# Expert transposes spread between products with half-matrix hand-overs, and token tiles kept transposed for the last stage

**Trace summary.** The page is one execution under the profiler, slowest core; times in us unless marked ns, Lnnn a source line. Parts: engine busy times, 40 slices in busy tenths (PEclk is TensorE's granted clock), DMA queues, the critical chain, the costliest instruction groups (busy, mean ns, idle before and its releaser), DMA issues. The chain is left out here.

```text
span 4463.0 us, 59483 instructions
## 1 busy us (share of the span) xinstructions
PE 3956.9 (89%) x21344; PEld 3190.5 (71%) x21344; DVE 3031.8 (68%) x3538; ACT 2165.1 (49%) x2169; POOL 1832.9 (41%) x1020
## 2 busy tenths in 40 slices
PE   7878348988888888699999979999999999899999
PEld 3434248878888888578888767777777777688887
DVE  5676459999999999777777544544554544355555
ACT  1666548989989899622222144444444444211111
POOL 0344459999999999723232200000000000122221
PEclk9988669999999999899999989999999999999999
DMA  8676473363463543343333266666566666466432
GB/s 262 232 264 237 188 223 110 113 194 110 142 175 114 168 145 114 116 152 132 127 132 127 80 219 225 221 206 220 207 205 220 222 208 219 171 226 212 164 126 101
DMA packets 325750, 784.18 MB, mean 176 GB/s; under 512 B 64529, under 2 KB 106769, under 8 KB 324561
## 3 DMA queue, kind: packets, MB, share of 16 engines
q1 hardware_dynamic: 293552, 714.67, 47.0%
q0 software_dynamic: 31744, 67.23, 5.1%
q10 hardware_dynamic: 288, 0.07, 0.0%
HBM read 603.64 MB, written 211.72 MB: 183 GB/s over the span
## 5 line engine op out<-in xcount | busy, mean ns | idle before, releaser
L911 POOL TENSOR_TENSOR h<-h,c 128x1024 f32<-128x1024 f32 x512 | 1206.5, 2426 | 51.1 <-DVE h L894 48.3
L894 DVE TENSOR_TENSOR_SCAN h<-da,dbu 128x1024 f32<-128x1024 f32 x512 | 1134.6, 2273 | 70.2 <-ACT dbu L860 49.6
L928 PE MATMUL psb<-m,du_taps 128*128 128x128 f32 x4096 | 579.5, 289 | 124.6 <-ACT dbu L860 79.0
L1767 DVE TENSOR_TENSOR wsp<-raw,wsp 128x4096 fp32r<-128x4096 f32 x96 | 424.8, 4426 | 336.1 <-ACT wsp L1724 336.1
L928 PEld LDWEIGHTS psb<-m,du_taps 128*128 128x128 f32 x4096 | 509.1, 195 | 191.8 <-ACT dbu L860 108.3
L867 ACT ACTIVATE da<-dl,ad 128x1024 f32<-128x1024 f32 x512 | 589.2, 1151 | 80.2 <-DVE h L894 68.2
L938 PE MATMUL psy<-ident,h 128*128 128x128 f32 x4096 | 562.1, 281 | 48.0 <-POOL h L911 27.4
L860 ACT ACTIVATE dbu<-psb 128x1024 f32<-128x1024 f32 x512 | 523.3, 1022 | 79.4 <-PE psb L928 70.1
L1633 POOL DMA_INDIRECT xg<-scratch_xn,ids x64 | 63.6, 993 | 1143.3 <-PE psT L1653 1126.5
L938 PEld LDWEIGHTS psy<-ident,h 128*128 128x128 f32 x4096 | 447.4, 143 | 84.4 <-POOL h L911 56.1
L1724 ACT ACTIVATE wsp<-raw 128x4096 fp32r<-128x4096 f32 x96 | 347.7, 3623 | 9.8 <-DMA raw<-in_w 9.6
(11 more groups left out here) (193 smaller groups left out, 7820.5 us busy)
## 6 DMA issues: line engine op xcount, KB each, us to landing
raw<-in_w SPq DMA_DIRECT2D x96, 2048.0 KB
du_taps<-scratch_duT SPq DMA_DIRECT2D x512, 128.0 KB, 2.9
scratch_duT<-duT SPq DMA_DIRECT2D x64, 512.0 KB, 3.4
c<-scratch_c SPq DMA_DIRECT2D x64, 512.0 KB, 8.5
scratch_ob<-ob SPq DMA_DIRECT2D x64, 512.0 KB, 10.9
xs<-in_x SPq DMA_DIRECT2D x32, 512.0 KB, 5.4
scratch_u<-u SPq DMA_DIRECT2D x32, 512.0 KB, 5.4
xz<-in_x SPq DMA_DIRECT2D x32, 512.0 KB, 3.9
```

The costliest lines, as they stand in the source:

```text
L894: dve.tensor_tensor_scan(h[:, k % HR, :], da[k % 2][:, :], dbu[:, (k // GN) % 2, k % GN, :], 0.0, ALU.mult, ALU.add).then_inc(s_scan, 1)
L911: pool.tensor_tensor(h[:, k % HR, :], h[:, k % HR, :], c[:, n, :], ALU.mult).then_inc(s_hc, 1)
L928: mm = pe.matmul(psb[:, j], duT[:, r * CP + j, :], m[:, g // 2, :, r * CP + j, g % 2 * GN:(g % 2 + 1) * GN], start=True, stop=True)
L1767: dve.tensor_tensor(wsp[:, slot, 1, :], raw[:, c, :], f32(wsp[:, slot, 0, :]), ALU.subtract).then_inc(s_wlo, 1)
```

**Starting point.**

- median of three runs: 4463.11 us (4462.84 to 4465.73)
- profiled execution, time / span: 4464.75 us / 4463.0 us
- busy: PE, DVE, ACT, POOL: 3956.9 us (89%), 3031.8 us (68%), 2165.1 us (49%), 1832.9 us (41%)
- granted TensorE clock, mean: 0.954 of full
- expert stage, first to last down product: about 2624 to 3851 us of the span
- stretch 2900 to 3400 (experts): PE 477.07, DVE 252.27, ACT 210.73 us busy; DMA share 0.62, 214 GB/s
- stretch 3900 to 4400 (last stage): PE 500.00, DVE 280.71, ACT 59.74 us busy; DMA share 0.50, 175 GB/s
- stretch 2300 to 2400 (`shared_pass` part 0): PE 100.00, DVE 78.44, ACT 22.37 us busy; DMA share 0.36, 129 GB/s
- first gate product of the experts: idle 8.7 us for the rest of its matrix (VectorE)
- first transposes of the last stage: idle 9.2 us for the token tile (DMA)
- first gate product of the last stage: idle 7.8 us for the rest of its matrix (VectorE)

**Computes.**

```python
x = x + tanh(g_xattn[0]) * mamba_block(ctx_1024, layernorm(x))   # (4, 1024, 1024), f32
t = layernorm(x).reshape(4096, 1024)
topk_idx, topk_w = gate(t)            # 4 of 32 experts for each token
# mixture of experts: CAP = 256 rows for each expert
buf = zeros(32, 256, 1024).at[flat_e, slot].set(repeat(t, 4), mode='drop')
h = silu(einsum('ech,ehf->ecf', buf, w1)) * einsum('ech,ehf->ecf', buf, w3)   # F = 512
ob = einsum('ecf,efh->ech', h, w2)
out = sum_over_4(ob[flat_e, slot] * topk_w)
# shared expert on every token, FS = 1024
shared = silu(t @ shared_gate) * (t @ shared_up) @ shared_down
x = x + tanh(g_ffn[0]) * (out + shared)
```

**Modification.** In `experts`, the six transpose rounds no longer stand in one block: the first comes in the middle of the second up product, the second after it, and the others between and after the four down products, with the hidden tile of t = 1 moved ahead of the second token round. Matrices are loaded, split and awaited in halves (`s_raw` has a semaphore for each half, and a product waits for the half it comes to). The order of the work of ScalarE, VectorE and the DMA queue follows this; w3 of the next expert is now split before the hidden tiles. In `shared_pass`, part 0 stores each split transposed tile, head and rest (1 MB), to a DRAM tensor, and part 1 loads it in place of the normalised tile (512 KB) and does no transposes, heads or rests of tokens. The buffers `xt`, `xn` and `psXT` are then absent from part 1. The diff, cut to its core:

```diff
             def load(t, par):
-                sp.dma_start(xt[:, par, :], gated[t] if route else xnd[t]).then_inc(s_x[par], 16)
                 if route:
+                    sp.dma_start(xt[:, par, :], gated[t]).then_inc(s_x[par], 16)
                     sp.dma_start(xin[:, par, :], x0[t]).then_inc(s_x[par], 16)
+                else:
+                    sp.dma_start(xT[:, par].bitcast(F32), dr["xT"][t]).then_inc(s_x[par], 16)
+
+            def store_transposed(t, par):
+                sp.wait_ge(s_xlo, 2 * t + 2)
+                sp.dma_start(dr["xT"][t], xT[:, par].bitcast(F32)).then_inc(s_xtst[par], 16)
...
+                        store_transposed(t, par)
...
-                        after(sp, s_xtr, t)
+                        after(sp, s_u, t)
                         load(t + 1, 1 - par)
...
+                    if route:
+                        pe.wait_ge(s_xlo, 2 * t + 2)
+                    else:
+                        pe.wait_ge(s_x[par], j * 16 + 16)
...
-                    if not last:
-                        x_transpose(t + 1, 1 - par, j + par)
+                    if route and not last:
+                        x_transpose(t + 1, 1 - par)
...
+                after(act, s_xtst[par], j * 16)
...
-                    if route:
-
-                        act.activation(xTf[:, par, ks, :], psX[:, hb], ACT.Copy).then_inc(s_xhi, 1)
+
+                    act.activation(xTf[:, par, ks, :], psX[:, hb], ACT.Copy).then_inc(s_xhi, 1)
...
-                    if not last:
+                    if route and not last:
                         x_rest(t + 1, 1 - par)
...
-        ROUNDS = [("h", 0, 0), ("x", 0, 0), ("x", 0, 1), ("h", 1, 0), ("x", 1, 0), ("x", 1, 1)]
+        ROUNDS = [("h", 0, 0), ("x", 0, 0), ("h", 1, 0), ("x", 0, 1), ("x", 1, 0), ("x", 1, 1)]
+        H_DONE = (1, 3)
+        X_DONE = (4, 6)
+        halves = (slice(0, WN // 2), slice(WN // 2, WN))
...
-            def load_matrix(e, j, x, m):
+            def load_matrix(e, x, m):
 
                 c = (3 * x + m) % 2
-                after(sp, s_wlo, 3 * e + m - 1)
-                src = (io["w1"], io["w3"], io["w2"])[m][e]
-                sp.dma_start(raw[:, c, :].rearrange("p (k f) -> p k f", k=KF if m == 2 else KH),
-                             src.rearrange("(k p) f -> p k f", p=P)).then_inc(s_raw[c], 16)
+                src = (io["w1"], io["w3"], io["w2"])[m][e].rearrange("(h k p) f -> h p k f", h=2, p=P)
+                for half in range(2):
+                    after(sp, s_wlo, 2 * (3 * e + m - 2) + half + 1)
+                    sp.dma_start(raw[:, c, halves[half]].rearrange("p (k f) -> p k f", k=(KF if m == 2 else KH) // 2),
+                                 src[half]).then_inc(s_raw[c][half], 16)
+
...
-                if not last:
-                    nj, nx = (j, x + 1) if x + 1 < XT else (j + 1, 0)
-                    load_matrix(e + 1, nj, nx, 0)
-                for t in range(TPE):
-                    if not first:
-                        sp.wait_ge(s_oa, TPE * (e - 1) + t + 1)
-                        sp.wait_ge(s_ob, TPE * (e - 1) + t + 1)
-                        sp.dma_start(dr["ob"].rearrange("(s p) h -> s p h", p=P)[TPE * (e - 1) + t], ob[:, t, :])\
-                            .then_inc(s_obst[t], 16)
-                if not (isinstance(e, int) and e + 2 >= NE):
+                known = isinstance(e, int)
+                if not (known and e == 0):
+                    store_rows(e - 1, 1)
+                if not (known and e + 2 >= NE):
                     for t in range(TPE):
 
                         sp.wait_ge(s_gat[t], e * 16 + 16)
                         load_ids(TPE * (e + 2) + t, (TPE * x + t) % IR)
-                if not last:
-                    load_matrix(e + 1, nj, nx, 1)
+                if not (known and e + 1 >= NE):
+                    load_matrix(e + 1, x + 1, 1)
+                    load_matrix(e + 1, x + 1, 2)
+                if not (known and e + 2 >= NE):
...
-            def product(dst, lhs, rhs, done):
-
-                for n, (l, r) in enumerate(zip(lhs, rhs)):
-                    pe.matmul(dst, l[0], r[0], start=(n == 0), stop=False)
+            def product(dst, lhs, rhs, done, ks, ready=None):
+
+                for k in ks:
+                    if ready is not None and k % (len(lhs) // 2) == 0:
+                        pe.wait_ge(s_wlo, ready + k // (len(lhs) // 2) + 1)
+                    l, r = lhs[k], rhs[k]
+                    pe.matmul(dst, l[0], r[0], start=(k == 0), stop=False)
                     pe.matmul(dst, l[0], r[1], start=False, stop=False)
-                    mm = pe.matmul(dst, l[1], r[0], start=False, stop=(n == len(lhs) - 1))
-                mm.then_inc(done, 1)
+                    mm = pe.matmul(dst, l[1], r[0], start=False, stop=(k == len(lhs) - 1))
+                if ks[-1] == len(lhs) - 1:
...
             def expert(e, j, x):
-                for m, dst, done, read in ((0, psG, s_g, s_sg), (1, psU, s_u, s_h)):
...
-                        product(dst[t][:], [[xT[:, t, part, k, :] for part in range(2)] for k in range(KH)],
-                                [weights_of(x, m, k, 0) for k in range(KH)], done)
-                for kind, t, hb, n, bank in rounds(e):
-                    transpose_round(kind, t, hb, n, bank, e if kind == "h" else e + 1)
...
+                first, last = isinstance(e, int) and e == 0, isinstance(e, int) and e == NE - 1
...
                 for t in range(TPE):
-                    pe.wait_ge(s_tlo, rest["h", t] + 1)
...
+                    pe.wait_ge(s_tlo, 2 * t + 2 if first else HEAD + (e - 1) * NR + X_DONE[t])
+                    gate_up(e, x, 0, t)
+                gate_up(e, x, 1, 0)
+                gate_up(e, x, 1, 1, range(KH // 2))
+                round_of("h", 0, 0)
+                gate_up(e, x, 1, 1, range(KH // 2, KH))
+                round_of("x", 0, 0)
+                pe.wait_ge(s_tlo, turn["h", 0, 0][0] + 1)
+                down(e, x, 0, 0)
+                round_of("h", 1, 0)
+                down(e, x, 0, 1)
+                round_of("x", 0, 1)
+                pe.wait_ge(s_tlo, turn["h", 1, 0][0] + 1)
+                down(e, x, 1, 0)
+                round_of("x", 1, 0)
+                down(e, x, 1, 1)
+                round_of("x", 1, 1)
...
+                    act.wait_ge(s_u, TPE * e + t + 1)
...
-                act.wait_ge(s_raw[c], ((3 * e + m) // 2) * 16 + 16)
...
-                act.activation(wsp[:, slot, 0, :], raw[:, c, :], ACT.Copy).then_inc(s_whi, 1)
+                    after(act, (s_g, s_u)[m - 1], TPE * e if not (isinstance(e, int) and e < 1) else 0)
+                for half in range(2):
+                    act.wait_ge(s_raw[c][half], ((3 * e + m) // 2) * 16 + 16)
+                    act.activation(wsp[:, slot, 0, halves[half]], raw[:, c, halves[half]], ACT.Copy).then_inc(s_whi, 1)
...
-                nj, nx = (j, x + 1) if x + 1 < XT else (j + 1, 0)
-                matrix_head(e, j, x, 2)
-                for t in range(TPE):
-                    silu(e, t)
+                matrix_head(e, x, 2)
+                silu(e, 0)
                 if not last:
-                    matrix_head(e + 1, nj, nx, 0)
-                splits(act, e, head)
+                    matrix_head(e + 1, x + 1, 0)
+                silu(e, 1)
+                if not last:
+                    matrix_head(e + 1, x + 1, 1)
+                split(e, head, "h", 0, 0)
+                split(e, head, "x", 0, 0)
                 out_half(e, 0)
-                if not last:
-                    matrix_head(e + 1, nj, nx, 1)
+                split(e, head, "h", 1, 0)
+                split(e, head, "x", 0, 1)
                 out_half(e, 1)
+                split(e, head, "x", 1, 0)
+                split(e, head, "x", 1, 1)
...
+                dve.wait_ge(s_whi, 2 * (3 * e + m) + half + 1)
+                dve.tensor_tensor(wsp[:, slot, 1, halves[half]], raw[:, c, halves[half]], f32(wsp[:, slot, 0, halves[half]]),
+                                  ALU.subtract).then_inc(s_wlo, 1)
...
-                nj, nx = (j, x + 1) if x + 1 < XT else (j + 1, 0)
-                matrix_rest(e, j, x, 2)
+                for half in range(2):
+                    matrix_rest(e, x, 2, half)
                 if not last:
-                    matrix_rest(e + 1, nj, nx, 0)
-                for t in range(TPE):
-                    dve.wait_ge(s_sg, TPE * e + t + 1)
-                    dve.wait_ge(s_u, TPE * e + t + 1)
-                    dve.tensor_tensor(sg[:, t, :], sg[:, t, :], psU[t][:], ALU.mult).then_inc(s_h, 1)
-                splits(dve, e, rest)
+                    for half in range(2):
+                        matrix_rest(e + 1, x + 1, 0, half)
+                    matrix_rest(e + 1, x + 1, 1, 0)
+                multiply(e, 0)
+                if not last:
+                    matrix_rest(e + 1, x + 1, 1, 1)
+                split(e, rest, "h", 0, 0)
+                multiply(e, 1)
```

(165 more changed lines are left out.)

22 lines of the change are left out of this document (11 added, 11 removed).

**Effect.** New time over old: 0.9709, so faster.

The changed kernel takes 4334.02 us (median of four runs, 4328.43 to 4337.49) against 4463.32 us (four runs, 4462.84 to 4465.73): ratio 0.9709, 95% interval 0.9693 to 0.9724, 129 us less. The profiled execution spans 4335.7 us against 4463.0, 127.3 us less.

The account below looks back on a forecast made before the run. The prediction took TensorE to bound the experts and the last stage. Its gains, 70 (rounds) + 5 (clock) + 4 (half matrices) + 28 (last stage) = 107 us, led to 4356 us, range 4338 to 4385 us.

Parts of the forecast that it names:

- What bounds it: Experts and last stage: TensorE bounds both; in the experts its PSUM bank waits, 33.6 and 26.6 us, go.
- The price of a round: Experts: six rounds cost 3.1 us against the block's 5.3 us, saving 2.2 us an expert, about 70 us over 32.
- The clock: Experts: the block lowered the granted clock at times; full clock gives back perhaps 5 us.
- Half matrices at the stage's start: Start of the experts: half matrices shorten the 8.7 us wait by about 4 us.
- Last stage: Last stage: 32 tiles lose 0.88 us of transposes each, 28 us.
- The stage's start: Start of the last stage: larger tile load stands before the weights, but work before the first product goes; counted zero.
- Stores in the earlier part: Part 0: 1 MB more stored per tile of about 18 us, off TensorE's path; zero.
- The way it could have gone wrong: Experts: a late half of w3 stalls TensorE at hidden transposes, 6 us each time, 190 us lost, 4546 us.

**Why the prediction was wrong: the right mechanisms, the experts' gain sized too small.**

Main cause of the measured gain (4463.32 to 4334.02 us): inside the block of six transpose rounds TensorE waited for VectorE to empty the two PSUM banks, and after some of these waits ran at half clock. With only the last-stage half of the change in place, letting the block use four banks instead of two cut the time from 4438.67 to 4367.55 us, 71 us, with nothing spread and no matrix halved. Spreading the rounds, as the change does, takes the waits away almost wholly (0.7 us are left of 60) and comes to 4334.02 us.

- **What bounds it.** The prediction said TensorE bounds both stages and that the bank waits go. Right: they fell from 60 us to 0.7 us, and between 2640 and 3750 us TensorE's instructions follow each other without a break.
- **The price of a round, the step that failed.** It said "a round of four so costs about 0.5 us, six rounds 3.1 us" and so 2.2 us saved for each expert, 70 us. The round costs 0.43 us in the timeline, 2.6 us for six, and the typical expert went from 38.93 to 36.18 us: 2.75 us, 85 us over 31 periods. The row it was read from said the same already: eight transposes of a token tile cost 0.79 + 0.09 = 0.88 us, four of them 0.44 us, six rounds 2.6 us. Even with the 0.09 us counted in full for each round it is 0.49 us and 2.9 us for six, not 3.1; over 192 rounds the difference cost 15 us.
- **The clock, sized too small.** It said "perhaps 5 us". Eight of the 31 periods before took 40.2 to 40.4 us instead of 38.9, with the same waits: the clock fell to half (1.2 GHz) in the last eight transposes of the block and the first down products. Their excess sums to 10.6 us. The first expert, with such a fall too, lost another 1.6 us more than the rounds explain (42.95 us, 38.56 after), and after the change all other periods are 36.17 to 36.19 us. The mean period, not the typical one, carries this: 31 x (39.42 - 36.26) = 97.9 us.
- **Half matrices at the stage's start, 4 us.** Right: the wait for the first split matrix fell from 8.7 to 4.9 us, and the way from the last tile ahead of the stage to its first gate product became 4.5 us shorter. With the rounds left in one block they gave little more: 4435.91 us with halves, 4438.67 us without, intervals that overlap.
- **Last stage, 28 us.** Right: 27.9 us in the profiles; alone this half took the kernel from 4464.18 to 4438.67 us, about 26 us. The stage's start, counted zero, became 0.4 us longer.
- **Stores in the earlier part, zero.** Right for the steady tiles, which stay at 20.29 us (the prediction took them for about 18 us, which is the distance in the last stage). Not quite for the first one: it takes 21.5 us in the kernel before and 24.3 to 25.5 us in all seven kernels that store the transposed tiles, and this part of the kernel is 2.6 us longer after the change. Why was not tested.
- **The way it could have gone wrong.** The prediction named it: w3, the expert's second matrix, is now split ahead of the first hidden tile, and a late half would stall TensorE. With halves it is in time (in the expert looked at the multiplication of the hidden tile ends 1.8 us before its transposes start). With whole matrices in nearly the same order it happened: 4498.02 us, TensorE waiting 100.8 us for hidden rests. With whole matrices and w3's split moved late it took 4354.7 us. So the halves are what allows the new order of the split work; the gain that shows as theirs alone is the 4 us at the start.

The sum by the profiles: 85 us by the rounds, 12.6 us by the clock and the first expert, 4.5 us at the start of the experts, 27.9 us in the last stage, less 2.6 us in the earlier part and 0.4 us at the hand-over, 127 us in place of 107. So 15 us come from the round's price and about 8 us from the clock: 4356 predicted and 4334 measured, below the range's 4338. The range allowed 18 us downwards; nothing in it covered a price for the rounds that was a fifth too high (3.1 instead of 2.6 us) and counted 32 times.

The Trainium skill, page "Perfetto Trace Analysis", section "Matmuls", says that independent groups should rotate through different PSUM banks so that the evacuation of one overlaps the next group's matmuls. The trace agrees: two more banks in turn were worth 71 us here.

**What to carry to other kernels.**

Price a small repeated piece by the starts of its neighbours, to two digits, and multiply only then. The idle column understates a stop: the two waits of one block were listed with 1.9 us in all, and taking them away shortened the expert by 2.75 us. A pipeline that waits for an evacuation can be mended by more banks or by products put between. Here four banks in the block brought 71 us and spreading 105 us, and whether the rounds were spread singly or in pairs made no difference (4334.02 and 4337.24 us). Moving split work ahead of something that TensorE needs puts its whole chain there (buffer free, load, rounded head, rest): here the load alone took 9.0 us from the free buffer. Measure that chain against the time left before doing it, and halve the pieces if it is close.

**What the runs showed of the hardware.**

- Two waits of about 1 us in a block of 5 to 6 us came with a fall of the granted clock to half (1.2 GHz) in 8 of the 30 periods after the first (7 and 8 in two other kernels with the same block), and it stayed there for the last transposes and three to five products (distance 0.43 instead of 0.23 us). The same 24 transposes in one block with four banks, where one wait of 0.2 us was left, let it fall in none (periods 36.96 to 37.00 us). So it took the waits, not the transposes alone; yet most experts with the same waits kept the full clock, and why was not found. The Trainium skill, page "TensorE: Matmul & The Clock Gate", section "A second HAM failure mode: psum-queue depth-cycling", describes short idles between matmul groups that rotate through banks making the clock change back and forth; the trace agrees, with the falls just named.
- After one longer wait of 3.15 us, with spread rounds and whole matrices, the products ran at half clock as well (0.53 over the 3 us that follow), and so in every expert of that kernel.
- Transposes of 128 x 128 f32 follow each other every 0.11 us at full clock, and products of 512 columns every 0.233 us, both below the durations listed (0.27 us for one transpose, 0.40 us for a product).
- The profiled executions differ before the experts: the last tile ahead of them starts at 2534.9 to 2541.0 us in seven kernels whose code is the same up to there. Distances inside a stage compare better than spans.
